# Constant matmuls ahead of five TensorE stages in the first and last tiles of a vision tower's last attention

## Chip, cores and metric
The kernel runs on one core of one Trainium2 chip. Times are device microseconds of one launch. A change is judged by the median time of the kernel with it against that of the kernel before.

## The reference, cut to what matters
Two transformer layers work on 32 small images, each with one class row and 64 patch rows of 192 values: patch embedding, a strided attention with 12 heads, a mixture of 8 experts, a quantized attention, and then the second expert layer, whose attention is the stage of this case. Its arithmetic:

```
Q = (src @ Wq.T + bq).reshape(B, T, H, hd)
K = (src @ Wk.T + bk).reshape(B, T, H, hd)
V = (src @ Wv.T + bv).reshape(B, T, H, hd)
logits = jnp.einsum('bqhd,bkhd->bhqk', Q, K) * scale
logits = gamma * _zscore_last(logits, T)
probs = jax.nn.softmax(logits, axis=-1)
attn = jnp.einsum('bhqk,bkhd->bqhd', probs, V).reshape(B, T, D)
attn = attn @ Wo.T + bo
x = _layernorm(src + attn, ln1_g, ln1_b)
gate_scores = jax.nn.softmax(x @ Wg.T + bg, axis=-1)
```

Behind it each row goes to the two best of four experts. Everything is in float32.

## The kernel before
The kernel is one program with an instruction stream per engine; semaphores order the streams. The stages run one after the other: patch embedding and first attention, routing and experts of layer 0, the quantized attention (`q_...`), the last attention (`z_...`, the one changed), routing and experts of layer 1, final norm.

The last attention works on tiles. Tile 0 holds the 32 class rows (their keys, queries and values only), tiles 1 to 16 hold 128 patch rows each, two images, and tile 17 (`ALL`) stands for the attention of the class rows, which is worked out last. `PAIRS` is 16 and `TILES` is 17. Each engine has its own hand-written order: a list of stages with a lag each (`ORDER_Z` for TensorE). Body i of the loop runs each stage of the list, in the list's order, for tile i minus its lag. For TensorE one body is therefore: class scores (lag 3), values (2), `p_t`, the transposes of the exponentials (4), `out_t` (5), queries (2), gate logits (8), `pv` (4), `x2_t` (7), output projection (5), `to_features`, the transposes of the input (1), `scores` (2), keys (1). Tile u's `scores` stand at the end of body u+2.

TensorE's stages share PSUM banks: 0 for the three kinds of transposes and the values, 1 for keys and queries, 2 for the output projection and two of the transposes of `p_t`, 3 for class scores and logits, 4 to 6 for the scores, 7 for the other transposes of `p_t` and for `pv`. Before a stage writes to a bank it waits until its reader is through (`bank0_taken` on line 1479, for example); before it reads its input it waits for that. ACT (ScalarE) copies most banks out and computes squares and exponentials, DVE (VectorE) centres keys, reduces scores and does the norms, POOL (GpSimd) takes roots and scales. The stage's functions stand in `z_tensor`: `to_features` 1491, `scores` 1527, `p_t` 1556, `out_t` 1586, `x2_t` 1611. `transposed` (line 1583 in the profile) issues the two transposes of `out_t` and `x2_t`. The class rows' own steps are `own_scores` (line 1624), `own_p_t` (1635) and `own_pv` (1646).

`constant_matmuls` (its matmul is line 801) multiplies the identity with itself, n times, into a bank that the next stage overwrites. It runs 20 times ahead of this stage and 14 times ahead of the experts of either layer; nobody reads what it writes.

Of the kernel before, what the change touches and what calls it, by code (L numbers as in the profile page):

```python
# [34 lines left out]
PAIRS = IMAGES // 2  # L35
# [23 lines left out]
WARM_Q = 24  # L59
WARM_EXPERTS = 14  # L60
WARM_Z = 20
EPS_LN = 1e-5
EPS_Z = 1e-5
MAGIC = 12582912.0
# [86 lines left out]
def issued_before(order, n, other, stage, t):  # L151

    names = [s for s, _ in order]
    lag = dict(order)
    done = t + lag[stage] - lag[other] + (names.index(other) < names.index(stage))
    return max(0, min(done, n[other]))


def wait(eng, sem, n):

    if n > 0:
        eng.wait_ge(sem, n)
# [21 lines left out]
def tile_of(u):  # L184

    return CLS if u == 0 else u - 1
# [5 lines left out]
def build(nc, x_feat, w_tok, w_small, rows_in, consts_in, w1_0, w2_0, w1_1, w2_1, out):  # L192
    with ExitStack() as ctx:
# [44 lines left out]
        def chunks(parts, width=P):  # L238
            return area(C * width, parts).rearrange("p (c t) -> p c t", c=C)
# [52 lines left out]
        xT = [chunks(97) for _ in range(2)]  # L292
# [18 lines left out]
        oT = [chunks(97) for _ in range(2)]  # L311
# [338 lines left out]
        def root(g, chain, mv, var_eps, rstd, done):  # L650

            chain.link(g.tensor_scalar(var_eps, mv[:, 1:2], EPS_LN, None, ALU.add))  # L652
            g.tensor_tensor(rstd, var_eps, minus_half, ALU.pow).then_inc(done, 1)
# [144 lines left out]
        def constant_matmuls(pe, bank, n):  # L798

            for _ in range(n):  # L800
                pe.matmul(PS[:, bank, 0:P], ident, ident, start=True, stop=True)
# [519 lines left out]
        def q_gpsimd(g, chain):  # L1321
            for stage, u in bodies(ORDER_Q, NQ):
                i = u % 2
                if stage == "moe":
                    g.wait_ge(set_up, 3)
                    g.wait_ge(q_var, u + 1)
                    wait(g, q_rstd, u)
                    chain.link(g.tensor_scalar(c_eps, c_mv[i][:, 1:2], EPS_LN, None, ALU.add))
                    g.tensor_tensor(c_rstd[i], c_eps, c_minus_half, ALU.pow).then_inc(q_rstd, 1)
# [97 lines left out]
        def before_z(other, stage, u):  # L1427

            return issued_before(ORDER_Z, NZ, other, stage, u) - 1
# [4 lines left out]
        def tile_z(m):  # L1434
            return CLS if m == ALL else m - 1
# [40 lines left out]
                store_normed(sp, m)  # L1476

        def z_tensor(pe):
            def bank0_taken(stage, u):

                wait(pe, z_xT_ready, issued_before(ORDER_Z, NZ, "xT", stage, u))
                wait(pe, z_v_taken, issued_before(ORDER_Z, NZ, "vproj", stage, u))
                wait(pe, z_oT_ready, before_z("oT", stage, u))
                wait(pe, z_x2T_ready, before_z("x2T", stage, u))
# [4 lines left out]
                wait(pe, z_q_taken, issued_before(ORDER_Z, NZ, "qproj", stage, u))  # L1489

            def to_features(u):
                pe.wait_ge(z_src, u + 1)
                bank0_taken("xT", u)
                for c in range(C):
                    mm = pe.transpose(PS[0:96, 0, c * P:(c + 1) * P], X1[:, tile_of(u), 96 * c:96 * c + 96], ident)
                mm.then_inc(z_xT_done, 1)
# [21 lines left out]
            def values(u):  # L1518
                pe.wait_ge(z_xT_ready, u + 1)
                bank0_taken("vproj", u)  # L1520
                x, n = (z_clsT, IMAGES) if u == 0 else (z_xT[u % 2], P)
                for c in range(C):
                    mm = pe.matmul(PS[0:n, 0, C * P:C * P + D], x[0:KC[c], c], w_small_at("qkv2", c, 2 * D, 3 * D),
                                   start=c == 0, stop=c == C - 1)
                mm.then_inc(z_v_done, 1)

            def scores(u):
                i = u % 2
                pe.wait_ge(z_q_taken, u + 1)
                pe.wait_ge(z_masked, u)  # L1530
                wait(pe, z_w_ready, u - 1)
                wait(pe, z_sq_ready, u - 1)
                for c in range(C):
                    for s in range(2):
                        for j in range(3):
                            r = slice(32 * j, 32 * j + 32)
                            mm = pe.matmul(PS[S * s:S * s + S, 4 + j, c * 2 * TOK:(c + 1) * 2 * TOK],
                                      z_qT[i][r, c, S * s:S * s + S],
                                      z_kblk[i][r, c, s].rearrange("p a t -> p (a t)"), start=True, stop=True)
                mm.then_inc(z_s_done, 1)  # L1540
# [13 lines left out]
                mm.then_inc(z_cls_done, 1)  # L1554

            def p_t(u):
                pe.wait_ge(z_ex_ready, u)
                wait(pe, z_pT_ready, u - 1)
                wait(pe, z_o_ready, before_z("pv", "pT", u))
                wait(pe, z_var2, before_z("oproj", "pT", u))  # L1560
                for b in range(6):
                    bank, at = (7, b * P) if b < 4 else (2, (b - 4) * P)
                    mm = pe.transpose(PS[:, bank, at:at + P],
                                      p_j[u % 2].rearrange("p g t -> p (g t)")[:, b * P:(b + 1) * P], ident)
                mm.then_inc(z_pT_done, 1)
# [14 lines left out]
            def transposed(m, src, done):  # L1580
                n = rows_of(m)
                for c in range(C):
                    mm = pe.transpose(PS[0:96, 0, c * P:c * P + n], src[0:n, 96 * c:96 * c + 96], ident[0:n, 0:n])  # L1583
                mm.then_inc(done, 1)

            def out_t(m):
                pe.wait_ge(z_o_ready, m)
                bank0_taken("oT", m)
                transposed(m, z_o[m % 2], z_oT_done)

            def out_projection(m):
# [7 lines left out]
                mm.then_inc(z_op_done, 1)  # L1599

            def x2_t(m):
                pe.wait_ge(z_x2_ready, m)
                bank0_taken("x2T", m)
                transposed(m, X1[:, tile_z(m)], z_x2T_done)

            def logits(m):
# [32 lines left out]
            def own_pv():  # L1639
# [3 lines left out]
                for t in range(PAIRS):  # L1643
# [6 lines left out]
            pe.wait_ge(q_s_taken, PAIRS)  # L1650
            constant_matmuls(pe, 6, WARM_Z)
            pe.wait_ge(set_up, 4)
            pe.wait_ge(h_quant, TILES)
            step = {"xT": to_features, "kproj": keys, "vproj": values, "qproj": queries, "cls": class_scores, "scores": scores, "pT": p_t,
                    "pv": pv,
                    "oT": out_t, "oproj": out_projection, "x2T": x2_t, "logits": logits}
            own_step = {"scores": own_scores, "pT": own_p_t, "pv": own_pv}
            for stage, u in bodies(ORDER_Z, NZ):
# [242 lines left out]
        def z_gpsimd(g, chain):  # L1901
# [17 lines left out]
            def scaled(m):  # L1919
                n, i = rows_of(m), m % 2  # L1920
                g.wait_ge(z_x2n, m)
                chain.link(g.tensor_scalar(z_eps2[0:n], z_mv2[i][0:n, 1:2], EPS_LN, None, ALU.add))
                chain.link(g.tensor_tensor(z_rstd2[0:n], z_eps2[0:n], c_minus_half[0:n], ALU.pow))
# [5 lines left out]
            for stage, u in bodies(ORDER_Z_POOL, NZ):  # L1929
                i, t = u % 2, tile_of(u)  # L1930
                if stage == "stats":
                    g.wait_ge(z_var, u + 1)
                    wait(g, z_rstd, u)
                    chain.link(g.tensor_scalar(c_eps, c_mv[i][:, 1:2], EPS_LN, None, ALU.add))
                    g.tensor_tensor(c_rstd[i], c_eps, c_minus_half, ALU.pow).then_inc(z_rstd, 1)
# [52 lines left out]
        def f_gpsimd(g, chain):  # L1988
# [3 lines left out]
            for a, b in ROOTS:  # L1992
                n = rows_u(a)
                g.wait_ge(f_var, b)
                chain.link(g.tensor_scalar(f_eps[0:n, a:b], f_mv[0:n, a:b, 1], EPS_LN, None, ALU.add))
                g.tensor_tensor(f_rs[0:n, a:b], f_eps[0:n, a:b], f_half[0:n, a:b], ALU.pow).then_inc(f_rstd, 1)
# [85 lines left out]
        @block.tensor  # L2082
        def _(pe):
            a_tensor(pe)
            r_tensor(pe, 0, lambda pe: pe.wait_ge(lg_taken, TILES))
            pe.wait_ge(loaded["experts0"], 16 * E0)
            m_tensor(pe, 0)
            q_tensor(pe)
            z_tensor(pe)
            r_tensor(pe, 1, lambda pe: pe.wait_ge(lg_taken, 2 * TILES))  # L2090
            pe.wait_ge(loaded_experts1, 16 * E1)
            m_tensor(pe, 1)
# [96 lines left out]
```

## Time and profile before

| | us |
|---|---|
| median of 3 timed runs | 916.19 |
| their lowest and highest | 913.05, 917.12 |
| profiled execution | 910.64 |
| its span | 908.5 |
| mean granted clock of TensorE in it | 0.866 |
| TensorE busy with matmuls | 738.7 |
| VectorE busy | 478.1 |

The span is the time from the first to the last instruction. The granted clock is the share of full speed, 2.4 GHz, at which TensorE was allowed to run; 0.50 is its lower level. The rows below come from this execution, and times in them count from the start of its span. PE is TensorE's matmuls, and a float32 matmul stands as two records, a float32 transpose as one. The last attention takes about the stretch from 480 to 672 us.

### The profile page before, as it was taken

Reading aid. Unit: us, or ns where it says so; the run is one execution under the profiler, and the core shown is the slowest. Engines: PE = TensorE matmul, PEld = TensorE weight load, DVE = VectorE, ACT = ScalarE, POOL = GpSimd, SP = SyncE. Lnnn points to the kernel's source line nnn. Section 1 sums busy time; section 2 is a strip of 40 time slices with the busy share of each in tenths; the row PEclk is TensorE's granted clock in tenths of the full one; section 3 lists DMA queues with packets and bytes.
Section 4 is the critical chain, followed back from the end, with each engine's and each line's share of the span. In section 5 each row is a group of like instructions: output and inputs, shape, how many; then the busy total and the mean of one; then the engine's idle time right before and its main releaser. Section 6 shows DMA issues by size and latency. Waiting matters only on the chain. (4 is left out here: it accounts for less than half of the span.)

```text
span 908.5 us, 19799 instructions
## 1 busy us (share of the span) xinstructions
PE 738.7 (81%) x6082; PEld 643.1 (71%) x6083; DVE 478.1 (53%) x1596; ACT 301.9 (33%) x833; POOL 366.1 (40%) x538
## 2 busy tenths in 40 slices
PE   3988788845999987989978989998746999999900
PEld 2766566624999985778757878887735999999900
DVE  3566566544212224897864699997345222222177
ACT  1222222211333322454423566664100333333300
POOL 0343334312344412333312589887212344444351
PEclk9999899867999995897877699997556999999955
DMA  6333632104766622100001112222004666666334
GB/s 198 117 105 94 211 96 68 36 21 112 191 183 180 179 64 69 41 19 10 6 1 15 23 24 59 63 47 72 24 24 115 190 181 181 179 180 181 88 110 111
DMA packets 84440, 87.77 MB, mean 97 GB/s; under 512 B 41649, under 2 KB 69450, under 8 KB 84236
## 3 DMA queue, kind: packets, MB, share of 16 engines
q1 hardware_dynamic: 71644, 66.73, 27.7%
q0 software_dynamic: 5760, 13.77, 4.9%
q10 hardware_dynamic: 6960, 6.32, 2.6%
q8 instruction: 40, 0.66, 0.3%
q14 instruction: 36, 0.29, 0.1%
HBM read 67.87 MB, written 14.21 MB: 90 GB/s over the span
## 5 line engine op out<-in xcount | busy, mean ns | idle before, releaser
L949 ACT ACTIVATE scratch<-banks,scratch 128x128 f32<-128x128 f32 x360 | 99.4, 376 | 195.6 <-PE banks L926 195.6
L935 PE MATMUL banks<-w_sb,scratch 128*128 x720 | 132.5, 334 | 0.0
L896 POOL DMA_INDIRECT results<-scratch,result_of x60 | 59.2, 987 | 152.9 <-DVE scratch L970 148.9
L935 PEld LDWEIGHTS banks<-w_sb,scratch 128*128 128x128 f32 x720 | 115.4, 190 | 7.0
L970 DVE TENSOR_TENSOR scratch<-banks,rows_sb 128x192 f32<-128x192 f32 x60 | 21.5, 358 | 182.2 <-PE banks L935 182.2
L920 PE MATMUL banks<-scratch,w_slots 128*128 128x128 f32 x720 | 90.5, 275 | 0.7 <-DMA w_slots<-in_w 0.6
L499 ACT ACTIVATE scratch<-banks 96x256 f32<-96x256 f32 (+3 forms) x117 | 42.2, 373 | 142.7 <-PE banks L389 73.3
L920 PEld LDWEIGHTS banks<-scratch,w_slots 128*128 128x128 f32 x720 | 85.2, 192 | 1.2 <-DMA w_slots<-in_w 1.1
L888 POOL DMA_INDIRECT scratch<-tokens,token_of x60 | 58.5, 975 | 59.8 <-issue 37.7
L1186 ACT ACTIVATE scratch<-banks,scratch 96x260 f32<-96x260 f32 (+3 forms) x97 | 53.0, 600 | 56.6 <-PE banks L1086 26.1
L394 PE MATMUL banks<-w_small_sb,scratch 96*128 96x192 f32 (+5 forms) x272 | 60.8, 371 | 5.3 <-DVE h_tok L570 4.2
L1666 ACT ACTIVATE scratch<-banks 96x256 f32<-96x256 f32 (+5 forms) x105 | 40.1, 404 | 74.6 <-PE banks L1583 25.5
L394 PEld LDWEIGHTS banks<-w_small_sb,scratch 96*128 96x128 f32 (+1 forms) x272 | 46.0, 204 | 18.8 <-issue 8.3
L926 PE MATMUL banks<-scratch,w_slots 64*128 64x128 f32 x720 | 56.3, 289 | 0.0
L926 PEld LDWEIGHTS banks<-scratch,w_slots 64*128 64x128 f32 x720 | 44.8, 187 | 7.2
L1503 PE MATMUL banks<-scratch,w_small_sb 96*96 96x128 f32 (+3 forms) x272 | 42.1, 304 | 0.8 <-ACT scratch L1666 0.8
L652 POOL TENSOR_SCALAR scratch<-scratch 128x1 f32<-128x1 f32 x34 | 7.5, 222 | 83.4 <-DVE scratch L546 83.4
L1086 PE MATMUL banks<-scratch,w_small_sb 96*96 96x130 f32 (+1 forms) x256 | 41.0, 327 | 0.0
L1227 DVE TENSOR_SCALAR scratch<-scratch 96x520 f32<-96x520 f32 (+5 forms) x81 | 26.6, 346 | 27.1 <-ACT scratch L1186 27.1
L1086 PEld LDWEIGHTS banks<-scratch,w_small_sb 96*96 96x96 f32 (+1 forms) x256 | 40.3, 207 | 0.2
L1503 PEld LDWEIGHTS banks<-scratch,w_small_sb 96*96 96x96 f32 (+1 forms) x272 | 36.4, 186 | 4.9 <-ACT scratch L1666 3.6
L1910 POOL TENSOR_TENSOR scratch<-scratch 128x12 f32<-128x12 f32 (+1 forms) x17 | 39.2, 2304 | 1.4
(273 smaller groups left out, 1446.5 us busy)
## 6 DMA issues: line engine op xcount, KB each, us to landing
w_slots<-in_w SPq DMA_DIRECT2D x60, 288.0 KB
w_slots<-in_w SPq DMA_DIRECT2D x180, 96.0 KB
w_sb<-in_w SPq DMA_DIRECT2D x12, 576.0 KB, 4.2
scratch<-in_x_feat SPq DMA_DIRECT2D x16, 384.0 KB, 3.1
tokens<-x_tok SPq DMA_DIRECT2D x17, 192.0 KB
scratch<-results ACTq DMA_DIRECT2D x16, 192.0 KB, 2.6
scratch<-scratch ACTq DMA_DIRECT2D x16, 168.0 KB, 2.4
tokens<-x_tok SPq DMA_DIRECT2D x17, 96.0 KB
```

The lines of the kernel that those rows point to most:

```text
L394: mm = pe.matmul(PS[:, bank, 0:b - a], xt[0:KC[c], c, :], w_small_at(name, c, a, b), start=c == 0, stop=c == C - 1)
L499: return act.activation(out_ap, in_ap, ACT.Copy)
L888: g.indirect_dma_start(out=XG_IN[t % 3], out_offset=None, in_=x_dram[0:1 + (TOP0, TOP1)[layer] * ROWS_X], in_offset=bass.IndirectOffsetOnA ...
L896: g.indirect_dma_start(out=y_dram, out_offset=bass.IndirectOffsetOnAxis(ap=RESULT[:, k - 4:k - 3], axis=0), in_=YG[t % 2], in_offset=None) ...
L920: pe.matmul(PS[:, 2 + 2 * k2 + half, k * P:(k + 1) * P], w1[:, n * P:(n + 1) * P], xt[:, 0], start=k == 0, stop=False, skip_group_check=True)
L926: mm = pe.matmul(PS[:, 2 + 2 * k2 + half, k * P:(k + 1) * P], w1[q, FF + k * P:FF + (k + 1) * P], xt[q, 1], start=False, stop=True, skip_g ...
L935: mm = pe.matmul(PS[:, 6 + k2, 0:D], HIDT[k2][:, k], W2[:, bass.ds(e, 1), k].rearrange("p a d -> p (a d)"), start=k == 0, stop=k == FFK - 1)
L949: last = act.activation(HIDT[k2][:, n], PS[:, 2 + 2 * k2 + n // PAIRS_FF, n % PAIRS_FF * P:(n % PAIRS_FF + 1) * P], func, bias=bias[k2][:, ...
L1086: mm = pe.matmul(PS[0:96, 1 + a, oc * 2 * TOK:(oc + 1) * 2 * TOK], w_small_at("qkv1", c, at, at + 96), x[0:KC[c], c], start=c == 0, stop=c ...
L1186: return act.activation(out_ap, in_ap, ACT.Identity, bias=c_magic[0:n], scale=scale[0:n])
L1503: mm = pe.matmul(PS[0:96, 1, (a * C + oc) * P:(a * C + oc) * P + n], w_small_at("qkv2", c, at, at + 96), x[0:KC[c], c], start=c == 0, stop ...
L1666: return act.activation(out_ap, in_ap, ACT.Copy)
```

## The change
In `z_tensor` a helper, `filled`, issues five constant matmuls if the tile is one of the first four (1 to 4) or one of the last (15, 16, 17). Five stages call it: `to_features`, `scores`, `p_t`, `out_t` and `x2_t`, each behind the waits for its banks and ahead of the wait for its input, which changes the order of the waits in these functions. The constant matmuls go to the bank that the stage writes next. The class rows' own steps (`own_scores`, `own_p_t`, `own_pv`) don't call it.

```diff
+FILL_Z, FILL_TILES = 5, 4
...
         def z_tensor(pe):
+            def filled(u, bank):
+
+                if 0 < u <= FILL_TILES or u > PAIRS - 2:
+                    constant_matmuls(pe, bank, FILL_Z)
+
...
             def to_features(u):
+                bank0_taken("xT", u)
+                filled(u, 0)
                 pe.wait_ge(z_src, u + 1)
-                bank0_taken("xT", u)
...
             def scores(u):
                 i = u % 2
+                wait(pe, z_w_ready, u - 1)
+                wait(pe, z_sq_ready, u - 1)
+                filled(u, 4)
                 pe.wait_ge(z_q_taken, u + 1)
                 pe.wait_ge(z_masked, u)
-                wait(pe, z_w_ready, u - 1)
-                wait(pe, z_sq_ready, u - 1)
...
             def p_t(u):
-                pe.wait_ge(z_ex_ready, u)
                 wait(pe, z_pT_ready, u - 1)
                 wait(pe, z_o_ready, before_z("pv", "pT", u))
                 wait(pe, z_var2, before_z("oproj", "pT", u))
+                filled(u, 7)
+                pe.wait_ge(z_ex_ready, u)
...
             def out_t(m):
+                bank0_taken("oT", m)
+                filled(m, 0)
                 pe.wait_ge(z_o_ready, m)
-                bank0_taken("oT", m)
                 transposed(m, z_o[m % 2], z_oT_done)
...
             def x2_t(m):
+                bank0_taken("x2T", m)
+                filled(m, 0)
                 pe.wait_ge(z_x2_ready, m)
-                bank0_taken("x2T", m)
                 transposed(m, X1[:, tile_z(m)], z_x2T_done)
```

## Rows read from the trace of the kernel before

**Rows 1.** The page, parts 1 and 2: busy time, and clock in 40 slices.
```profile
PE 738.7 (81%) x6082; PEld 643.1 (71%) x6083; DVE 478.1 (53%) x1596; ACT 301.9 (33%) x833; POOL 366.1 (40%) x538
...
PEclk9999899867999995897877699997556999999955
```

**Rows 2.** Windows: length, busy PE, PEld, DVE, ACT, POOL, PE clock, DMA share, GB/s.
```profile
568.00:572.00 4.00, 3.97 (x64) 3.29 (x62) 3.73 (x18) 2.42 (x7) 3.39 (x5) 1.00 0.36 63
...
652.00:656.00 4.00, 4.00 (x27) 4.00 (x27) 0.00 (x0) 0.00 (x0) 0.00 (x0) 0.50 0.00 0
```

**Rows 3.** Windows of the 20 constant matmuls alone (line 801), at either clock.
```profile
473.40:476.55 3.15, 3.15 (x14) 3.15 (x15) 0.50 0.00 0
476.55:479.63 3.08, 3.07 (x27) 2.87 (x26) 1.00 0.00 0
```

**Rows 4.** Timeline of PE in a steady body: start, duration, line, records, idle before.
```profile
571.32 0.69 PE L1537 MATMUL banks<-w_slots,scratch 32*64 32x130 f32 x24
...
574.76 0.87 PE L1563 MATMUL banks<-consts_sb,scratch 128*128 128x128 f32 x6 [0.53 <-ACT scratch L1684]
575.48 0.38 PE L1583 MATMUL banks<-consts_sb,scratch 128*96 128x128 f32 x2
575.69 1.04 PE L1503 MATMUL banks<-scratch,w_small_sb 96*96 96x128 f32 x8
...
578.58 0.82 PE L1597 MATMUL banks<-w_small_sb,scratch 96*128 96x192 f32 x4
...
579.75 0.69 PE L1537 MATMUL banks<-w_slots,scratch 32*64 32x130 f32 x24
```

**Rows 5.** Timeline of PE in the first bodies of the stage.
```profile
484.21 0.64 PE L1495 MATMUL banks<-consts_sb,x_tok 128*96 128x128 f32 x2
...
491.78 0.69 PE L1537 MATMUL banks<-w_slots,scratch 32*64 32x130 f32 x24 [1.24 <-ACT w_slots L1735]
...
497.97 0.66 PE L1495 MATMUL banks<-consts_sb,x_tok 128*96 128x128 f32 x2 [0.65 <-DVE x_tok L1862]
498.73 1.16 PE L1537 MATMUL banks<-w_slots,scratch 32*64 32x130 f32 x24
...
510.66 1.15 PE L1537 MATMUL banks<-w_slots,scratch 32*64 32x130 f32 x24
...
520.87 0.69 PE L1537 MATMUL banks<-w_slots,scratch 32*64 32x130 f32 x24
...
524.30 0.87 PE L1563 MATMUL banks<-consts_sb,scratch 128*128 128x128 f32 x6 [0.51 <-ACT scratch L1684]
...
528.65 0.69 PE L1537 MATMUL banks<-w_slots,scratch 32*64 32x130 f32 x24
...
532.66 0.87 PE L1563 MATMUL banks<-consts_sb,scratch 128*128 128x128 f32 x6 [1.09 <-ACT scratch L1684]
...
537.33 0.40 PE L1495 MATMUL banks<-consts_sb,x_tok 128*96 128x128 f32 x2 [0.38 <-ACT scratch L1666]
537.66 0.69 PE L1537 MATMUL banks<-w_slots,scratch 32*64 32x130 f32 x24
```

**Rows 6.** Timeline of PE from `scores` of tile 16 to the stage's end.
```profile
621.35 0.69 PE L1537 MATMUL banks<-w_slots,scratch 32*64 32x130 f32 x24
...
624.95 1.54 PE L1563 MATMUL banks<-consts_sb,scratch 128*128 128x128 f32 x6 [2.35 <-ACT scratch L1684]
...
634.78 1.54 PE L1563 MATMUL banks<-consts_sb,scratch 128*128 128x128 f32 x6 [1.74 <-ACT scratch L1684]
...
646.71 2.74 PE L1635 MATMUL banks<-consts_sb,scratch 32*64 32x16 f32 x48 [5.13 <-DVE scratch L1816]
...
650.56 10.41 PE L1646 MATMUL banks<-scratch,w_sb 128*96 128x12 f32 x64
...
665.82 0.63 PE L1583 MATMUL banks<-consts_sb,x_tok 128*96 128x128 f32 x2 [1.84 <-DVE scratch L1832]
...
672.12 0.37 PE L1613 MATMUL banks<-w_small_sb,scratch 96*32 96x4 f32 x4 [0.31 <-ACT scratch L1666]
```

## The prediction
> **What bounds the kernel now.** I read the page first. TensorE (PE) is busy for 81% of the span and VectorE (DVE) for 53%, and the clock line shows where TensorE ran below full speed: the slices of the last attention are two dips, at its start and at its end, with full speed between them [rows 1]. The windows view of one steady stretch has both engines almost full, PE 3.97 and DVE 3.73 of 4.00 us; the window inside the class rows' last step has PE busy for 4.00 of 4.00 us at a granted clock of 0.50, the lower of the two levels, 1.2 GHz, and nothing else running [rows 2]. So one question is who sets the pace of a steady body, and the other is what the two dips cost.
>
> Call S(u) the start of `scores(u)`. From S(10) to S(11) a steady body takes 579.75 - 571.32 = 8.43 us, and the only idle time of PE that the timeline shows in it is 0.53 us ahead of the transposes of `p_t`, waiting for ACT's exponentials [rows 4]. So PE works for some 7.9 us of 8.43. Every other stage starts when its predecessor in program order is through. DVE is as full, but what is queued on PE is what a fill lengthens, and there is half a microsecond of room per body.
>
> The early dip shows in the duration of one and the same group, the 24 records of `scores`: 0.69 us at 491.78, 1.16 at 498.73, 1.15 at 510.66, and 0.69 again at 520.87 [rows 5]. So the clock was at its lower level from after S(1) until shortly before S(4). Those bodies took 11.93 us (S(2) to S(3)) and 10.21 us (S(3) to S(4)); the next, of the same stages at full clock, took 7.78 with 0.51 of it idle, thus 7.27 of work. The late dip starts after `scores(16)` at 621.35, ahead of a wait of 2.35 us, and lasts to the end of the stage: the transposes of `p_t` take 1.54 us there against 0.87 in the steady body [rows 4, 6].
>
> **The change, part by part.**
> *What is added.* 20 fills in the first four tiles (five stages each) and 12 at the end: two each for `xT`, `scores` and `pT` (tiles 15 and 16) and three each for `oT` and `x2T` (15, 16, 17). Each is five constant matmuls, ten records, as the 20 constant matmuls ahead of the stage are 40. At the lower level 3.15 us hold 15 records, at the full level 3.08 us hold 27 [rows 3]. One fill is F = 10 x 3.08/27 = 1.14 us at full clock and 10 x 3.15/15 = 2.1 us at half: 36 us in all, or 67. The question is only how much of it falls into waits.
>
> *The moved waits.* Waits for banks come ahead of the fill and the wait for the input behind it. In a tile without a fill all waits are the same, two of them in another order: nothing. In a tile with one, everything behind it in PE's order waits F longer unless the input was late anyway. No queue of DMAs is moved; the loads that SP issues follow `z_pv_done` and are not late.
>
> *Start.* The first fill stands before the transposes of tile 1 at 484.21, which run at the lower level, 0.64 us for two against 0.38 at full clock [rows 4, 5]. It costs 2.1 there. What follows it is a nearly unbroken run (keys, values, queries), so the clock may come up a little earlier. Then the fills ahead of xT(2) and scores(1) fall partly into the 1.24 us that PE waits for ACT's masks. By this S(1) comes later by 0.8 (clock up right behind the first fill) to 2.6 us (up as now); I take 1.7.
>
> *S(1) to S(2).* Now 6.95 us, and not PE's: xT(3) waits for DVE until 6.2 us after S(1). The fill ahead of it is free. The fill ahead of scores(2) comes behind xT(3): 6.2 + 0.3 + 1.14 = 7.65, so +0.7.
>
> *S(2) to S(3).* Full clock now holds, as the 1.24 us gap and the thin groups around it have dense work among them. Work is 7.27 less the out transposes and projection, which this body lacks (0.21 + 0.82 by [rows 4]), so 6.2; three fills 3.4; about 0.5 of waiting for the exponential with its first table load: 10.1 against 11.93, so -1.8.
>
> *S(3) to S(9).* Five bodies with three, two, three, two and one fill, and a sixth with one. S(3) to S(4): 7.27 + 3F = 10.7 against 10.21, +0.5. S(4) to S(5): 7.27 + 2F = 9.55 against 7.78, +1.8. S(5) to S(6): now 9.01, of it 1.09 and 0.38 idle, so 7.54 + 3F = 10.96, +1.95. S(6) to S(7) has its fills behind `p_t`, so that the half microsecond ahead of `p_t` stays: +2F = 2.3. The next two: +1.14 each.
> Sum of the start: 1.7 + 0.7 - 1.8 + 0.5 + 1.8 + 1.95 + 2.3 + 2.3 = +9.4 us. The full clock gives back some 6.5 us over these bodies; the fills take 20 x 1.14 (one at 2.1) less what waits hide.
>
> *The middle* is the same code, and a lag of PE isn't made up, as 7.9 of 8.43 us are work. +0.
>
> *S(13) to S(16), still at full clock.* The fills of xT(15), xT(16), scores(15) and scores(16) are all behind `p_t` in their bodies: 4 x 1.14 = +4.6.
>
> *Tail.* The fill of pT(15) lies in the wait of 2.35 us and that of pT(16) in 1.74: free but for 0.4, if at half clock. The fill of oT(15) stands between pT(16) and pv(16); DVE scales the class rows' scores only after pv(16), and the class rows are what PE waits for next, 5.13 us. So it costs up to 2.1. The fill of oT(16), behind the class rows' transposes, delays the 64 records at 650.56 by up to 2.1, since ACT's copies end just then. These 64 take 10.41 us and PE is fully busy in them, yet at the lower level [rows 2, 6]; no fill stands inside, and the one ahead of them is preceded by 48 thin records and a long idle. I leave them at 10.4. The fill of oT(17) hides behind DVE's sums of the class rows. From x2T(15) at 665.82 to logits(17) at 672.12 there are three fills in 6.3 us. All at half clock they add 5.7 (the third partly hides behind the norm on POOL); if the fills bring the clock up after the first, they add 2.0, as the stages between them get shorter. The run there is dense, so I take 2.0.
> Sum of the tail: 0.4 + 2.1 + 2.1 + 2.0 = +6.6, between -8.6 (full clock all through, below) and +10.3 (half clock all through).
>
> *Total:* 9.4 + 4.6 + 6.6 = +20.6 us. The profiled execution took 910.64 us (span 908.5 and 2.1 around it): 931.2. The three timed runs lie above it, with a median of 916.19; I add the sum to the median: 936.8, rounded 936.5. The experts behind the stage wait for its last tile, and shift by as much; by how much their own constant matmuls bring the clock up earlier or later is +-1 us.
>
> **The rivals.**
> *Full clock to the end of the stage: 922.* Fills fill the gaps, and the clock stays up through the tail. Then pT(16) comes 1.6 us earlier, pv(16) gains 1.05 net of its fill, the 48 thin records 1.3, oT(16) with its fill costs 0.5, the 64 records halve (-5.2), the rest -0.8 + 0.8, and the sum is about -8.6 + 0.5 for the 5.13 us wait, which stays. 9.4 + 4.6 - 8.3 = +5.7: 921.9. For it: a fill stands in each of the first two gaps. Against it: the 5.13 us wait has none, and 10.41 us of unbroken thin records left the clock low [rows 2, 6].
> In the Trainium skill, "TensorE: Matmul & The Clock Gate", Part 1, activity releases the throttle and a sustained busy run brings full clock; by that rule alone the 64 records would run mostly at full clock now, and do not: the trace has PE busy for the whole window at 0.50. The same page's "Why this matters for your kernels" has the clock fall only after a long idle gap, by which the fills of the first four tiles would buy nothing, since the gap there was 1.24 us; here the clock did fall around it, and the trace decides.
>
> *The clock falls in the first tiles all the same: 948.* Then fills of 2.1 us stand in bodies at half clock: the three bodies S(1) to S(4) take some 1.2 to 3 us more each than now and the clock comes up about where it does now or one body later; with the tail at +10.3 the sum is 9.4 + 7 + 4.6 + 10.3 = +31.3. For it: bodies with PE fully busy at the lower level exist now. Against: a fill is the densest work there is here, and it stands right behind the queries.
>
> *Faster: DVE sets the pace, and the fills ride free: 903.* DVE is at 3.73 of 4.00 us in the steady window [rows 2], and what the timeline draws as PE's work may be waiting inside it. Then no fill in a body costs anything, the start gains its 6.5 us and the tail some 6.6 of the 8.6 above: 916.2 - 6.5 - 6.6 = 903. It decides from the point at which PE has 2F to 3F, 2.3 to 3.4 us, of true room per body; the timeline shows 0.53, and the stages follow each other without a gap.
>
> *Nothing much changes: 916.* The timed runs lie 2.4 to 6.5 us above the profiled one. If that were a longer stretch of half clock in these bodies, which the fills end, it would pay for the tail's part or more. Nothing in the trace shows it.
>
> **How the numbers follow.** Forecast (early clock up, tail mostly low) 0.58; full clock to the end 0.17; low in the first tiles 0.12; faster 0.07; no change 0.06. The likeliest time is 936.5. Rivals at 922 and 945 or so are to be inside, with the bounds of start (9.4 -0.9/+0.9) and tail (+3.7 more): 919 to 946. About 0.5%, 4.6 us, is what a measurement can tell from no change here. Faster 0.07, same 0.07, slower 0.86.
>
> **What would show it.** In the profile after: 320 more records of the constant matmuls' line, 32 groups of ten, 1.14 us each from S(1) on; S(1) to S(9) longer by 5 to 9 us than now, with `scores` at 0.69 in all bodies; the last steady bodies unchanged at 8.43; S(14) to S(16) longer by 3.4; the 64 records of the class rows still at about 10.4 us; the wait of `p_t` for ACT gone in tiles 1 to 4. Wrong would be: steady-length bodies of 8.4 us with two or three fills inside (then PE was not the pace), or 5.2 us for the 64 records (then the tail's clock is up), or `scores` at 1.16 us past S(2).

## The result, and the profile after

| | before | after |
|---|---|---|
| median of the timed runs, us | 916.65 (4 runs) | 928.25 (4 runs) |
| lowest and highest | 913.05, 917.21 | 926.21, 929.88 |
| profiled execution | 910.64 | 926.21 |
| its span | 908.5 | 924.0 |
| mean granted clock | 0.866 | 0.893 |

The ratio of after to before is 1.0134, with a 95% interval of 1.0098 to 1.017: slower by 9 to 16 us. The forecast was 936.5, in a range of 919 to 946. So the direction and the range held, and the sum, +20.6, was too large for the timed runs, +11.6.

The page of after, parts 1 and 2, answers to [rows 1]:

```profile
PE 759.3 (82%) x6402; PEld 666.9 (72%) x6403; DVE 479.4 (52%) x1596; ACT 302.1 (33%) x833; POOL 365.8 (40%) x538
...
PEclk9999899857999985999968999999666999999965
```

PE has 320 records more, as 32 fills of ten must give. The clock is higher than before in both dips, and yet the time is longer: the clock row alone would have suggested a gain.

The timeline of PE in the first bodies of after answers to [rows 5] (start, duration, line, records, idle before; L802 is the constant matmuls, L1545 `scores`, L1502 the transposes of the input, L1572 those of `p_t`; in the kernel before, `x2_t` begins at line 1601, and 1611 is its line here):

```profile
481.90 2.48 PE L802 MATMUL banks<-consts_sb 128*128 128x128 f32 x10
...
490.08 1.73 PE L802 MATMUL banks<-consts_sb 128*128 128x128 f32 x10
...
491.87 1.28 PE L802 MATMUL banks<-consts_sb 128*128 128x128 f32 x10
493.08 0.69 PE L1545 MATMUL banks<-w_slots,scratch 32*64 32x130 f32 x24
...
496.71 1.28 PE L802 MATMUL banks<-consts_sb 128*128 128x128 f32 x10
499.27 0.42 PE L1502 MATMUL banks<-consts_sb,x_tok 128*96 128x128 f32 x2 [1.28 <-DVE x_tok L1873]
499.53 1.28 PE L802 MATMUL banks<-consts_sb 128*128 128x128 f32 x10
500.74 0.69 PE L1545 MATMUL banks<-w_slots,scratch 32*64 32x130 f32 x24
...
511.01 0.69 PE L1545 MATMUL banks<-w_slots,scratch 32*64 32x130 f32 x24
...
521.34 0.69 PE L1545 MATMUL banks<-w_slots,scratch 32*64 32x130 f32 x24
...
530.55 0.69 PE L1545 MATMUL banks<-w_slots,scratch 32*64 32x130 f32 x24
...
541.29 0.69 PE L1545 MATMUL banks<-w_slots,scratch 32*64 32x130 f32 x24
...
551.67 0.69 PE L1545 MATMUL banks<-w_slots,scratch 32*64 32x130 f32 x24
...
560.94 0.69 PE L1545 MATMUL banks<-w_slots,scratch 32*64 32x130 f32 x24
...
570.21 0.69 PE L1545 MATMUL banks<-w_slots,scratch 32*64 32x130 f32 x24
```

`scores` takes 0.69 us in all bodies shown: the clock stays up from S(1) until the end of the stage nears. The bodies, read off as differences, took 7.66, 10.27, 10.33, 9.21, 10.74, 10.38, 9.27 and 9.27 us. The fill ahead of xT(3) at 496.71 lies in a wait (1.28 us of idle are left behind it); behind the fill of pT(1) 0.44 us are left. In the bodies from S(3) to S(6) PE has no idle time in the timeline at all, and in those from S(6) to S(9) it has 0.22 us ahead of `p_t`, where the kernel before has 0.46 to 0.53.

The end of the stage in after answers to [rows 6] (L1646 the class rows' own transposes, L1657 their 64 records, L1624 the gate logits):

```profile
632.16 0.69 PE L1545 MATMUL banks<-w_slots,scratch 32*64 32x130 f32 x24
...
635.02 0.88 PE L1572 MATMUL banks<-consts_sb,scratch 128*128 128x128 f32 x6 [0.39 <-ACT scratch L1695]
...
641.26 2.47 PE L802 MATMUL banks<-consts_sb 128*128 128x128 f32 x10 [1.33 <-DVE scratch L1806]
643.52 1.36 PE L1572 MATMUL banks<-consts_sb,scratch 128*128 128x128 f32 x6
...
654.88 2.75 PE L1646 MATMUL banks<-consts_sb,scratch 32*64 32x16 f32 x48 [6.00 <-DVE scratch L1827]
657.55 2.50 PE L802 MATMUL banks<-consts_sb 128*128 128x128 f32 x10
659.85 0.64 PE L1592 MATMUL banks<-consts_sb,scratch 128*96 128x128 f32 x2
...
660.99 10.39 PE L1657 MATMUL banks<-scratch,w_sb 128*96 128x12 f32 x64
...
677.82 1.63 PE L802 MATMUL banks<-consts_sb 128*128 128x128 f32 x10 [1.75 <-DVE scratch L1843]
...
685.98 1.36 PE L802 MATMUL banks<-consts_sb 128*128 128x128 f32 x10
...
687.86 0.29 PE L1624 MATMUL banks<-w_small_sb,scratch 96*32 96x4 f32 x4 [0.31 <-ACT scratch L1677]
```

The transposes of pT(15) run at full clock, 0.88 us. Those of pT(16) take 1.36 us: they begin at half clock, as their fill did, and the clock comes up near their end. From S(16) the own transposes come after 22.7 us instead of 25.4. The clock falls again in the 6.00 us of idle time ahead of them. From there on it is mostly low, three of the five fills take 2.3 us from start to start of the next stage, and the last logits stand 55.7 us behind S(16) instead of 50.8.

From the first input transposes to the last logits the stage took 191.3 us in the profile of before (480.78 to 672.12) and 209.5 in that of after (478.34 to 687.86): +18.2. The stages ahead of it were 2.4 us shorter in this execution. The medians of the timed runs differ by 11.6 us only, and the experiments start from that gap.

### The profile page after: what moved, and what is told of

It is laid out like the page before. It is cut to its first block, busy times and chain, and to the rows that moved or that the text cites. A ratio compares the mean times of both kernels' runs of the same rounds, so it can differ in the third digit from the quotient of the medians.

```text
span 924.0 us, 20432 instructions
## 1 busy us (share of the span) xinstructions
PE 759.3 (82%) x6402; PEld 666.9 (72%) x6403; DVE 479.4 (52%) x1596; ACT 302.1 (33%) x833; POOL 365.8 (40%) x538
## 4 chain that ended last, share of the span: by engine, by line
PE 62%; DVE 17%; issue 8%; POOL 4%; ACT 3%; DMA 3%; ACTq 2%; SPq 1%; POOLq 0%; DVEq 0%
PE banks L936 14%; PE banks L921 9%; PE banks L927 6%; PE banks L802 4%; PE banks L384 4%; PE banks L395 4%; PE banks L1510 3%; ACTq L525 2%; DVE scratch L546 2%; PE banks L1087 2%; DVE scratch L1228 2%; PE banks L1584 2%; POOL scratch L1921 1%; PE banks L390 1%; PE banks L1657 1%
## 5 line engine op out<-in xcount | busy, mean ns | idle before, releaser
L802 PE MATMUL banks<-consts_sb 128*128 128x128 f32 x464 | 69.7, 310 | 3.1 <-DVE scratch L1843 1.8
L1187 ACT ACTIVATE scratch<-banks,scratch 96x260 f32<-96x260 f32 (+3 forms) x97 | 52.8, 600 | 52.5 <-PE banks L1147 22.7
L802 PEld LDWEIGHTS banks<-consts_sb 128*128 128x128 f32 x464 | 65.1, 222 | 4.7 <-issue 4.3
L1510 PE MATMUL banks<-scratch,w_small_sb 96*96 96x128 f32 (+3 forms) x272 | 38.7, 287 | 0.8 <-ACT scratch L1677 0.8
L384 PE MATMUL banks<-scratch 128*128 128x192 f32 x192 | 39.4, 359 | 0.0
```

Source lines behind the costliest of these rows:

```text
L384: mm = pe.matmul(PS[:, 0, 0:D], x_in[(u - 1) % 3][:, k, :], w_tok_sb[:, k, :], start=k == 0, stop=k == FK - 1)
L1187: return act.activation(out_ap, in_ap, ACT.Identity, bias=c_magic[0:n], scale=scale[0:n])
L1510: mm = pe.matmul(PS[0:96, 1, (a * C + oc) * P:(a * C + oc) * P + n], w_small_at("qkv2", c, at, at + 96), x[0:KC[c], c], start=c == 0, stop ...
```

## The experiments

The time that a kernel is compared with is the median of before in the same session: 915.0 for the first four kernels, 915.8 for the next four, 915.9 for the last four. "The stage" is the stretch just named, and times of S(u) are counted from its first input transposes.

**Before again.** No edit.

> The kernel before, unchanged, for a second profile. The profiled execution of before took 910.64 us, the timed ones 913 to 917. Theory A (where the clock comes up in the first bodies of the last attention varies from execution to execution, and the profiled one was early): this profile shows scores at 1.16 us in one or two bodies more than the first, and the stage from the first input transposes to the last gate logits longer by 2 to 6 us than 191.3. Theory B (the difference lies in other stages): that stage takes 191 +- 1 us again, and the difference stands ahead of it or behind it.

Measured: 916.9 us (911.5 to 917.6 in ten runs), profiled at 917.6. Its stage took 196.2 us (482.63 to 678.82), 4.9 more than in the first profile. The rows of `scores` say where:

```profile
493.64 0.69 PE L1537 MATMUL banks<-w_slots,scratch 32*64 32x130 f32 x24 [1.24 <-ACT w_slots L1735]
500.62 1.16 PE L1537 MATMUL banks<-w_slots,scratch 32*64 32x130 f32 x24
512.55 1.16 PE L1537 MATMUL banks<-w_slots,scratch 32*64 32x130 f32 x24
525.58 1.15 PE L1537 MATMUL banks<-w_slots,scratch 32*64 32x130 f32 x24
536.06 0.69 PE L1537 MATMUL banks<-w_slots,scratch 32*64 32x130 f32 x24
```

S(4) too is at half clock here, against 0.69 in [rows 5]. Five other kernels of this study that leave the first bodies as they were have been profiled (the last tiles alone, the waits alone, the tail's waits, and the two with fills in middle tiles): all have 1.15 or 1.16 at S(4), and S(4) 43 us behind the first transposes instead of 40.1. The timed runs point the same way. The first profile has a mean granted clock of 0.866 and this one 0.860; of the 71 executions of before that the later kernels were compared with, 22 have 0.865 or more and 49 less, if this figure tells the two cases apart. The profile on which the prediction rests showed the rarer, shorter case, and theory A holds.

**The fills of tiles 1 to 4 alone.**

```diff
-                if 0 < u <= FILL_TILES or u > PAIRS - 2:
+                if 0 < u <= FILL_TILES:
```

> The change with the fills of tiles 1 to 4 alone. By my sum (PE sets the pace, the fills cost 1.14 us each less what waits hide, the clock stays up from scores(1) on) these cost 9.4 us, of which the middle gives nothing back: 926, and scores at 0.69 us in all bodies. Rival (the clock gained pays for them, because before is mostly slower there than its profile showed): 916 to 920.

Measured: 920.6, ratio 1.0073 (1.0044 to 1.0101). `scores` is at 0.69 throughout, and S(16) stands 149.9 us behind the first transposes. That is 9.3 us more than in the first profile of before (140.6), for which my sum had 9.4, and 4.4 more than in the second (145.5). So the sum was right for the execution from which it was made, though its terms were not (see below), and the timed difference of 5.6 is near the usual one.

**The fills of tiles 15 to 17 alone.**

```diff
-                if 0 < u <= FILL_TILES or u > PAIRS - 2:
+                if u > PAIRS - 2:
```

> The change with the fills of tiles 15 to 17 alone. By my sum 4.6 us ahead of scores(16) and 6.6 behind: 927. If the clock of the tail pays for more than it did in the profile of after, 916 to 922. The first bodies look like those of before. The costs of this one and of the one with the first tiles add up to that of the whole change (11.6 by its timed runs) if the two ends are independent.

Measured: 923.3, ratio 1.0094 (1.006 to 1.0128), thus +8.3; the stage took 204.0 us, +7.8 over the second profile of before. S(13) to S(16) took 28.6 us against 24.7. The two ends alone cost 5.6 and 8.3, together 13.9, within the interval of the whole change. The code of the tail is that of the whole change, but its clock was not: here the fill of pT(16) ran at full clock, and the class rows' 64 records, which took 10.39 us in after, took 7.67. A row of the timeline and two windows inside it (length, busy PE, PEld, DVE, ACT, POOL, PE clock, DMA share, GB/s):

```profile
655.83 7.67 PE L1657 MATMUL banks<-scratch,w_sb 128*96 128x12 f32 x64
...
656.50:658.00 1.50, 1.50 (x20) 1.50 (x19) 0.00 (x0) 0.00 (x0) 0.00 (x0) 1.00 0.00 0
...
659.50:663.30 3.80, 3.80 (x26) 3.80 (x26) 0.00 (x0) 0.00 (x0) 0.00 (x0) 0.50 0.00 0
```

The records began at full clock behind the fill of oT(16), and the clock fell inside them with PE busy throughout. So the time of these records isn't fixed by the code either.

**The waits moved, nothing filled.**

```diff
-FILL_Z, FILL_TILES = 5, 4
+FILL_Z, FILL_TILES = 0, 4
```

> The change with no constant matmul in the fills: only the order of the waits changes. Mine: no cost, 916.6 +- 2. Rival (waiting for the banks first holds up a stage): slower by over 2 us.

Measured: 916.0, ratio 1.0011 (0.9989 to 1.0034). The order of the waits costs nothing that these runs can tell.

For the other kernels the condition is replaced by a table of stages and tiles, everything else being as in the change:

```diff
-FILL_Z, FILL_TILES = 5, 4
+FILLS = {('scores', 1): 5, ('scores', 2): 5, ('xT', 2): 5, ('xT', 3): 5}
...
-            def filled(u, bank):
+            def filled(stage, u, bank):
...
-                if 0 < u <= FILL_TILES or u > PAIRS - 2:
-                    constant_matmuls(pe, bank, FILL_Z)
+                constant_matmuls(pe, bank, FILLS.get((stage, u), 0))
```

**Four fills in the first two bodies** (the table above).

> Only four fills, all in the first two bodies: ahead of xT(2), scores(1), xT(3) and scores(2). Theory A: the clock is up until S(3) at least, and as the bodies behind are dense by themselves it stays up: 908 to 913. Theory B: it falls again behind S(2): 914 to 919.

Measured: 907.6, ratio 0.991 (0.9885 to 0.9936), 8.3 us faster than before. The timeline of PE around S(2) and S(3) (L1544 is `scores`, L1571 `p_t`, L1501 the input's transposes, as this kernel is numbered):

```profile
498.17 1.28 PE L802 MATMUL banks<-consts_sb 128*128 128x128 f32 x10
500.73 0.42 PE L1501 MATMUL banks<-consts_sb,x_tok 128*96 128x128 f32 x2 [1.28 <-DVE x_tok L1872]
500.99 1.28 PE L802 MATMUL banks<-consts_sb 128*128 128x128 f32 x10
502.20 0.69 PE L1544 MATMUL banks<-w_slots,scratch 32*64 32x130 f32 x24
...
506.68 0.88 PE L1571 MATMUL banks<-consts_sb,scratch 128*128 128x128 f32 x6 [1.56 <-ACT scratch L1694]
...
510.18 0.69 PE L1544 MATMUL banks<-w_slots,scratch 32*64 32x130 f32 x24
```

Four of the twenty early fills are enough to hold the clock. S(2) to S(3) takes 7.98 us instead of 10.27 with all of them, even with 1.56 us of idle ahead of `p_t`, and S(16) comes after 136.5 us against 149.9. The sixteen others only cost, some 13 us. Which of the four are needed was not tried one by one.

**Five fills, ahead of scores(1), (2), (3), pT(1) and pT(2).**

```diff
+FILLS = {('scores', 1): 5, ('scores', 2): 5, ('scores', 3): 5, ('pT', 1): 5, ('pT', 2): 5}
```

> Only five fills: five constant matmuls ahead of scores(1), scores(2), scores(3), pT(1) and pT(2), nothing else. Theory A (a few fills that stand in waits hold the clock up, the rest is pure cost): scores at 0.69 us in all bodies, S(16) about 137 to 141 us after the first input transposes against 145.5 in three of four profiles without fills, and 908 to 912 in all. Theory B (it takes most of the 20 fills to hold the clock): scores at 1.16 us at S(2) or S(3), 915 to 920.

Measured: 910.9, ratio 0.9949 (0.9931 to 0.9967). It is one fill more than in the kernel before this, at other places, and it gains less. With nothing ahead of xT(3), PE idles 2.48 us there, and the clock, still full at the start of this idle time, is at half when it ends; the fill of scores(2) then takes 2.34 us:

```profile
496.98 0.63 PE L1501 MATMUL banks<-consts_sb,x_tok 128*96 128x128 f32 x2 [2.48 <-DVE x_tok L1872]
497.41 2.34 PE L802 MATMUL banks<-consts_sb 128*128 128x128 f32 x10
499.68 1.16 PE L1544 MATMUL banks<-w_slots,scratch 32*64 32x130 f32 x24
```

S(3) is at full clock again, a body or two sooner than in before. Whether the fill ahead of pT(1) did that isn't shown, and as xT(2) has no fill here either, the loss isn't pinned to xT(3) by a kernel of its own. Neither theory was right in full: the time is A's, the row at S(2) B's.

**Thin matmuls in the same four places.**

```diff
+                for _ in range(FILLS.get((stage, u), 0)):
+                    pe.matmul(PS[:, bank, 0:12], ident[:, 0:P], ident[:, 0:12], start=True, stop=True)
```

> The four fills of the first two bodies again, at the same places, but each of six thin matmuls, 12 columns instead of 128, of about the same time (0.163 us a record at half clock by the class rows' records). Theory A (what holds the clock up is how much work the array does): scores at 1.16 us from S(2) on, as before, and 916 to 920. Theory B (it is enough that PE doesn't idle): scores at 0.69 in all bodies and 907 to 909.

Measured: 914.9, ratio 1.0003 (0.9982 to 1.0025). PE has no idle time in the timeline from 486.97 until 0.47 us ahead of the `p_t` at 512.21, and still `scores` runs at half clock at S(2) and S(3):

```profile
491.42 1.41 PE L1483 MATMUL banks<-consts_sb 128*128 128x12 f32 x12
...
492.92 1.41 PE L1483 MATMUL banks<-consts_sb 128*128 128x12 f32 x12
494.25 1.03 PE L1545 MATMUL banks<-w_slots,scratch 32*64 32x130 f32 x24
...
501.00 2.58 PE L1483 MATMUL banks<-consts_sb 128*128 128x12 f32 x12
...
506.36 1.16 PE L1545 MATMUL banks<-w_slots,scratch 32*64 32x130 f32 x24
```

The first two fills took 1.26 and 1.33 us from their start to that of the next stage, where the dense ones took 1.16 and 1.21, and load the same 128 x 128 weights; the clock fell inside S(1), where it stayed up with the dense ones. So a busy PE isn't enough to hold it up, and the work that the matmuls give the array counts. At the end of the dip this execution is like the first profile of before: the clock is up again before S(4), and S(3) to S(4) takes 10.24 us.

**One fill per steady body, behind and ahead of the room.** Tiles 5 to 14, ahead of x2T in one kernel and of pT in the other.

```diff
+FILLS = {('x2T', u): 5 for u in range(5, 15)}
```

> One fill in each of ten steady bodies: five constant matmuls ahead of x2T of tiles 5 to 14, none elsewhere. PE sets the pace, as predicted: 1.14 us each, bodies of 9.57 instead of 8.43, +11.4. By the profile of the change, whose bodies with one fill ahead of x2T took 9.27: +8.4. DVE or a chain over POOL sets the pace and the fill rides free: +0 to 2.

```diff
+FILLS = {('pT', u): 5 for u in range(5, 15)}
```

> One fill in each of ten steady bodies, ahead of pT of tiles 5 to 14, where PE idles for 0.5 us. PE sets the pace: 7.9 + 1.14, bodies of about 9.0 instead of 8.43, +6 us: 922 to 923, less than the 9 us that the ten fills ahead of x2T cost. A chain over POOL and DVE sets the pace: +0 to 3.

Measured: 925.0, ratio 1.0099 (1.0068 to 1.0131), with bodies of 9.2 to 9.6 us, for x2T, and 919.0, ratio 1.0047 (1.0022 to 1.0072), with bodies of 8.8 us, for pT. So a fill in a steady body is mostly paid for ahead of x2T, about 0.9 us of its 1.12, and by a third ahead of pT, 0.3 to 0.4. It costs less than I had worked out. First, a row of the timeline is longer than the time it takes up. These two rows are from after, in a steady body without a fill (L1530 the values):

```profile
588.74 0.90 PE L1530 MATMUL banks<-w_small_sb,scratch 96*128 96x192 f32 x4
590.15 0.85 PE L1572 MATMUL banks<-consts_sb,scratch 128*128 128x128 f32 x6 [0.52 <-ACT scratch L1695]
```

These are from the pT kernel (L1529 the values):

```profile
587.88 0.90 PE L1529 MATMUL banks<-w_small_sb,scratch 96*128 96x192 f32 x4
588.61 1.28 PE L802 MATMUL banks<-consts_sb 128*128 128x128 f32 x10
589.73 0.82 PE L1571 MATMUL banks<-consts_sb,scratch 128*128 128x128 f32 x6
```

The values are drawn 0.90 us long in both, but the next stage starts 0.73 us behind their start if it has nothing to wait for. The last 0.17 us are room too: 0.52 + 0.17 = 0.69 us of the fill's 1.12 were free there, which leaves 0.43, near the measured 0.36 per body.

Second, and this changes who sets the pace: one steady body of before, from S(10) to S(11), and one of the pT kernel, as windows (columns as above):

```profile
571.32:579.75 8.43, 7.87 (x97) 6.90 (x96) 8.02 (x26) 5.55 (x13) 7.57 (x12) 1.00 0.27 58
...
577.07:585.86 8.79, 8.78 (x108) 8.09 (x107) 8.12 (x26) 5.51 (x13) 7.50 (x12) 1.00 0.26 57
```

In before VectorE waits for no other engine in the eight bodies from 546.02 to 613.49, while PE waits some 0.5 us in each. So without fills it is VectorE's stream, 8.43 us a body with what lies between its instructions, that sets the pace, and PE has room. With a fill ahead of pT it is the other way round: PE has no wait left in its 8.79 us, and VectorE waits 0.26 us a body for PE's `pv`. Less the fill PE needs 8.79 - 1.12 = 7.67 us, so its room in a steady body was 8.43 - 7.67 = 0.76 us, and 1.12 - 0.76 = 0.36 is just what a body became longer. Ahead of x2T a fill uses less of this room: the wait ahead of `p_t` only shrinks from 0.52 to 0.22 us, and VectorE waits for PE and for ACT, up to 0.32 us each.

**Fills in the tail's waits.** pT(15), pT(16), and 20 constant matmuls ahead of the class rows' own transposes.

```diff
+FILLS = {('pT', 15): 5, ('pT', 16): 5}
+FILL_OWN = 20
...
             def own_p_t():
-                pe.wait_ge(z_cls_p, 1)
                 wait(pe, z_pT_ready, PAIRS)
                 wait(pe, z_o_ready, before_z("pv", "pT", ALL))
+                constant_matmuls(pe, 7, FILL_OWN)
+                pe.wait_ge(z_cls_p, 1)
```

> Fills at the end of the stage that stand in waits alone: five constant matmuls ahead of pT(15) and pT(16), and 20 ahead of the class rows' own transposes, where PE idles for 5.1 to 6 us. First bodies as before. Theory A (thin records run at half clock only because the clock was low when they began): own transposes at 1.4 us instead of 2.75 and the 64 records of the class rows at 5 to 6 us instead of 10.4, 908 to 911. Theory B (the thin records let the clock fall by themselves): the 64 records start at full clock and end at half, 7 to 9 us, 912 to 914. If the 20 constant matmuls run at half clock they take 8.4 us and overrun the wait by 2 to 3 us: 916 to 919.

Measured: 912.0, ratio 0.9961 (0.9942 to 0.9979), 3.8 us faster than before. The 20 constant matmuls took 4.70 us inside the wait, the own transposes 1.60 instead of 2.75 us; but the clock fell before their 64 records, which took 10.41 us as ever. In time this is theory B's, by another way.

**Both ends.** The four early fills and those of the tail's waits.

> The four fills of the first two bodies (907.6 on their own, 8.3 below before) and the fills in the tail's waits (912.0, 3.8 below before) together. If the two ends are independent: 12.1 below before, 903 to 905.

Measured: 903.6, ratio 0.9876 (0.9845 to 0.9907), 12.3 below before. The sum of the parts was 12.1, so within the interval (8.5 to 14.2 us) the ends are independent.

**And one fill ahead of oT(16)**, between the own transposes and the 64 records.

```diff
+FILLS = {..., ('pT', 15): 5, ('pT', 16): 5, ('oT', 16): 5}
```

> As the kernel with both ends, and one fill more, ahead of oT(16), between the class rows' own transposes and their 64 records. Theory A (the 64 thin records stay at full clock if it is up when they begin): 64 records in 5 to 6 us, 898 to 901. Theory B (they let it fall by themselves): 7 to 9 us at first full and then half, 901 to 904. If the clock falls before they begin all the same: 10.4 us, and the fill costs 0 to 2: 903 to 907.

Measured: 901.7 (895.5 to 907.7), ratio 0.9875 (0.9835 to 0.9915); against the one before it the gain isn't clear. In its profile, which is the fastest of its six executions, the records began at full clock, and fell to half inside:

```profile
636.66 1.38 PE L803 MATMUL banks<-consts_sb 128*128 128x128 f32 x10
...
638.46 7.08 PE L1658 MATMUL banks<-scratch,w_sb 128*96 128x12 f32 x64
```

One of its windows (length, busy PE, PEld, DVE, ACT, POOL, PE clock, DMA share, GB/s):

```profile
640.00:645.00 5.00, 5.00 (x46) 5.00 (x45) 0.00 (x0) 0.00 (x0) 0.00 (x0) 0.72 0.00 0
```

PE was busy for all of this window and the granted clock fell in it, as in the kernel with the last tiles alone. The wide spread of this kernel's times fits a fall that comes sooner or later; that this is its cause isn't shown.

## Why the prediction was right, and where its sizes were off

*What bounds the kernel.* Right for the bodies with fills, which is where the change acts, and wrong for the steady bodies of before. There VectorE waits for nothing and sets the pace, and PE's room is 0.76 us and not the 0.53 that the timeline draws. The rival at 903 had the right engine, but needed 2.3 to 3.4 us of room; fills in steady bodies cost 0.4 and 0.9 us (the two middle kernels), and it falls.

*F.* 1.12 us at full clock from its start to that of the next stage (588.61 to 589.73 above; 1.14 said), and 2.3 at half (657.55 to 659.85; 2.1 said).

*The first four tiles.* Predicted +9.4 us. The profile of after has S(9) at 91.9 us from the first transposes against 82.1: +9.8, of which the next body gave 0.35 back (8.08 us against 8.43), where I had nothing made up in the middle. Body for body: S(1) 3.7 us later (1.7 said, 2.6 at most; the clock came up no sooner, and the three fills ahead of S(1), some 2.3, 1.6 and 1.2 us, had only the 1.24 us of the wait to fall into), S(1) to S(2) 7.66 (7.65 said), S(2) to S(3) 10.27 (10.1), then 10.33, 9.21, 10.74, 10.38, 9.27, 9.27 where the sum had 10.7, 9.55, 10.96, 10.64, 9.57, 9.57: 0.2 to 0.4 less each, as the wait ahead of `p_t` shrank from about 0.5 to 0.22 us or to nothing and a drawn end is room too. So it was partly luck that the sum came out: a start 2.0 us dearer than said made up for cheaper bodies.

*The step that failed* is the one that set the profiled execution against the median, "I add the sum to the median". It took the early dip of one execution as that of all, "the clock was at its lower level from after S(1) until shortly before S(4)". In the second profile, and in five more, it lasts one body longer, and the stage takes 196.2 us instead of 191.3. In the profiles with the early fills there is no dip that could vary. So the fills gave back about 5 us more in the timed runs than in my sum, and the rival "nothing much changes", which named this and found nothing for it in the trace, held the missing part. With it my sum is 20.6 - 4.9 = 15.7, at the upper end of the measured 9 to 16 us, and the +18.2 of the profiles is 18.2 - 4.9 = 13.3, near the 11.6 of the timed runs and the 13.9 of the two ends alone.

*S(13) to S(16).* Predicted +4.6: 28.6 us in the profile of after against 24.7 in the first of before, +3.8. Here too the wait ahead of `p_t` shrank, to 0.22 us.

*The tail.* Predicted +6.6, between S(16) and the last logits; 55.7 - 50.8 = +4.9. Two terms were off and partly cancel. Up to the own transposes I had +2.5 for low clock, and it was -2.6, as the clock stayed up for most of it. From there on I had 2.1 + 2.0 and it was +7.6, in three parts. The fill of oT(16) took 2.3, about as said. The fill of oT(17), which I had put at nothing "behind DVE's sums of the class rows", cost 1.6: those sums stand behind VectorE's copy of the gate logits, and VectorE now waited 1.49 us for these, as they stand behind that fill in PE's order. And from x2T(15) to the last logits it was +3.7 and not 2.0, as the clock did not come up for good behind the fill of x2T(15), only for short stretches (the fills at 677.82 and 685.98 are drawn 1.63 and 1.36 us long). The 64 records took 10.39 us, as said, but that was luck in part: with the same fills they took 7.67 us in the profile of the last tiles alone.

*Slips in the sums.* In the rival at 922, -8.6 + 0.5 is -8.1 and not -8.3. The rival at 948 lies outside the range that was to hold it, which ends at 946. Neither changes a verdict.

*The rule of the Trainium skill.* "TensorE: Matmul & The Clock Gate", Part 1, on activity and clock holds here in its general form, but not if one reads it as PE being busy: thin matmuls in the place of dense ones left the clock low, and in the kernel with the fill ahead of oT(16) it fell with PE busy for 5.00 of 5.00 us.

*What stays open.* Why the clock comes up a body earlier in some executions of the same program than in others. No kernel was made to move the start of the stage in time. Nor was it tried how much work in a fill is enough.

## What to carry to other kernels

In this kernel constant matmuls paid where TensorE would mostly have been idle anyway: four fills around the waits at the start gained 8 us. The same with sixteen more, in bodies where TensorE had three quarters of a microsecond of room, lost 6. Put them ahead of the wait, one by one, look for idle time left behind each, and make them dense. To find who sets the pace of a loop, ask each engine's stream for its waits: the one that waits for nobody sets it, and an engine that is nearly as busy may still have room. And profile the kernel before twice when a clock's dip carries a term of the sum: one execution may be the rare one.

## What the runs showed that was not expected

- The same program's clock comes up before S(4) in one profile and only before S(5) in another, 4.9 us of stage apart, and so it does in five other kernels with the same first bodies; the timed runs of before spread over 909.6 to 918.2 us.
- A stream of matmuls with 12 columns doesn't hold the clock: the 64 records took 10.4 us at half clock with PE busy throughout, and 7.08 and 7.67 us in two profiles in which they began at full clock, which fell inside them.
- A record's drawn end hides room: 0.90 us drawn, 0.73 until the next stage could start.
- In the steady bodies of before VectorE sets the pace, without one wait, and TensorE, with 7.87 us drawn busy of 8.43, has 0.76 us of room.
- The kernel with the early fills and those of the tail's waits, 903.6 us, beats both the kernel before (915.9) and the changed one (928.3).
